# Cross attention: x turned one turn early, queries between the two halves of the old scores, the first exponentials ahead of the squares

**Profile.** One profiled execution on the slowest core, in us unless ns is written; L12 is line 12 of the kernel. 1 busy time (PEld: TensorE's weight loads), 2 busy tenths in 40 slices (PEclk: granted clock), 3 DMA queues, 4 the chain that ended last, 5 costly groups with the idle time before them and its releaser, 6 DMA issues.

```text
span 734.1 us, 11432 instructions
## 1 busy us (share of the span) xinstructions
PE 598.5 (82%) x4062; PEld 482.3 (66%) x4068; DVE 430.6 (59%) x952; ACT 250.8 (34%) x736; POOL 304.1 (41%) x380
## 2 busy tenths in 40 slices
PE   2899798886999299995498898898998888887363
PEld 1777677665977156554387787787886766765362
DVE  5899999945844022224455555565564676775545
ACT  2333233213332033321053253252345456556020
POOL 0346666643524720005756776775672111111101
PEclk9999999988999789998789999999999998898677
DMA  7150000620031522423000000000000000000001
GB/s 245 50 181 21 15 15 17 238 101 1 2 141 58 196 84 94 137 93 130 0 16 15 1 16 14 1 15 2 1 1 8 9 8 17 9 1 2 0 1 57
DMA packets 20535, 36.96 MB, mean 50 GB/s; under 512 B 2784, under 2 KB 17536, under 8 KB 19584
## 3 DMA queue, kind: packets, MB, share of 16 engines
q1 hardware_dynamic: 15840, 28.53, 11.7%
q0 software_dynamic: 1536, 4.20, 1.7%
q10 hardware_dynamic: 3104, 3.52, 1.4%
HBM read 27.03 MB, written 9.20 MB: 49 GB/s over the span
## 4 chain that ended last, share of the span: by engine, by line
issue 39%; PE 21%; POOL 18%; POOLq 12%; ACT 3%; DVE 3%; DMA 2%; DVEq 1%; SPq 0%; ACTq 0%
PE PS L1707 4%; PE PS L1807 4%; POOLq L642 4%; POOL WK L643 4%; POOL WK L278 3%; ACT WK L1409 2%; PE PS L1728 2%; PE PS L1833 2%; POOL slots_dram L593 2%; POOLq L542 2%; PE PS L1791 2%; POOL X L501 2%; POOL shift L524 2%; PE PS L1726 1%; POOLq L523 1%
## 5 line engine op out<-in xcount | busy, mean ns | idle before, releaser
L1226 ACT ACTIVATE WK<-PS 128x256 f32<-128x256 f32 (+4 forms) x160 | 64.6, 443 | 90.6 <-PE PS L1728 16.7
L1409 ACT ACTIVATE WK<-PS,nmx 128x64 f32<-128x64 f32 (+1 forms) x128 | 41.6, 348 | 92.4 <-DVE nmx L1094 92.2
L1791 PEld LDWEIGHTS PS<-XT,big 128*128 128x128 f32 x512 | 60.6, 195 | 8.3 <-DVE WK L1086 3.1
L1791 PE MATMUL PS<-XT,big 128*128 128x128 f32 x512 | 64.8, 281 | 1.2 <-DVE WK L1086 0.4
L1547 PE MATMUL PS<-WK,const 128*128 128x256 f32 x256 | 59.7, 394 | 3.1 <-DVE WK L798 3.1
L1547 PEld LDWEIGHTS PS<-WK,const 128*128 128x128 f32 x256 | 50.8, 199 | 12.4 <-issue 4.9
L1833 PE MATMUL PS<-big,WK 128*128 128x256 f32 x256 | 56.7, 380 | 0.7 <-ACT WK L1226 0.7
L1807 PE MATMUL PS<-WK 128*128 128x128 f32 (+1 forms) x256 | 38.5, 311 | 21.4 <-POOL WK L643 21.4
L1833 PEld LDWEIGHTS PS<-big,WK 128*128 128x128 f32 x256 | 48.1, 190 | 7.6 <-ACT WK L1226 1.5
L1807 PEld LDWEIGHTS PS<-WK 128*128 128x128 f32 x256 | 37.0, 226 | 24.1 <-POOL WK L643 14.0
L497 POOL TENSOR_TENSOR ve<-mv,const 128x1 f32<-128x1 f32 x16 | 3.2, 200 | 111.0 <-DVE mv L698 111.0
(11 more groups left out here) (277 smaller groups left out, 1369.0 us busy)
## 6 DMA issues: line engine op xcount, KB each, us to landing
gu_w<-in_gu_w SPq DMA_DIRECT2D x1, 3528.0 KB, 11.1
slots_dram<-gu_w ACTq DMA_DIRECT2D x1, 2944.0 KB, 10.8
WK<-slots_dram SPq DMA_DIRECT2D x23, 128.0 KB, 2.1
tiles_dram<-WK SPq DMA_DIRECT2D x23, 128.0 KB, 1.7
WK<-taps_dram SPq DMA_DIRECT2D x16, 128.0 KB, 2.9
WK<-in_expert_down_w SPq DMA_DIRECT2D x1, 2048.0 KB, 7.7
big<-in_wq SPq DMA_DIRECT2D x1, 2048.0 KB, 7.6
big<-in_wo SPq DMA_DIRECT2D x1, 2048.0 KB, 7.9
```

Of the source, the lines that this page charges most:

```text
L1226: return act.activation(dst, src, ACT.Copy)
L1409: last = act.activation(weights(i)[:, n * w:(n + 1) * w], PS[:, k, n * w:(n + 1) * w], ACT.Exp, bias=nmx[:, b % 2, h:h + 1], scale=D1 ** - ...
L1791: last = pe.matmul(item_ps(2 + i)[:, n * T:(n + 1) * T], wq[:, k, c:c + D1], XT[:, b % 2, k, :], start=(k == 0), stop=(k == KC - 1))
```

**Starting point.**

| | before |
|---|---|
| median of 3 runs (lowest, highest) | 731.44 us (731.01, 736.47) |
| the profiled execution's own time, its span | 736.15 us, 734.1 us |
| busy in the span: PE, DVE, ACT, POOL | 598.5, 430.6, 250.8, 304.1 us |
| 588.2 to 602.3 us, one turn: PE, DVE, ACT busy | 12.05, 10.38, 8.20 us |
| granted TensorE clock in that turn | 0.88 |
| 575 to 672 us: DVE waited for ACT before the first reduction of `normalise_qk` | 14.2 us in 7 waits, longest 2.2 |

**Computes.**

```python
# x (8, 128, 256), context (8, 128, 256), 32 heads of 8 channels
q = rmsnorm(x @ Wq.T, per head)
k = rmsnorm(context @ Wk.T, per head)
v = context @ Wv.T
o = softmax(q @ k.T / sqrt(8)) @ v            # per head
x = layernorm(x + o)
...
```

**Change tried.** Three things are moved, in the order of instructions alone. TensorE now turns x for the item to come (`coming`) at the end of a turn, ahead of the transposes of the new queries and keys, and ScalarE copies it there, ahead of the transposed queries. TensorE's queries of the new item stand between the first and the second half of the old scores. ScalarE's squares of the new item stand between the first four and the last four exponentials of the old.

```diff
@@ ScalarE
             def turn(new, old):
+                if old:
+                    exponentials(*old, 0)
                 if new and new != (0, 0):
-                    xt_copy(*new, "E")
                     squares(*new)
                 if old:
-                    exponentials(*old, 0)
                     exponentials(*old, 1)
                     copy_oT(*old)
+                if new and new != (PAIRS - 1, 1):
+                    xt_copy(new[0] + new[1], 1 - new[1], "E")
                 if new:
                     copy_qT(*new)
@@ TensorE
             def turn(new, old, coming):
-                if new and new != (0, 0):
-                    turn_x(*new, 4, "E")
-                    cross_queries(*new)
                 if old:
                     pe.wait_ge(S["E_qT_sb"], nth(*old))
                     pe.wait_ge(S["E_kT_sb"], nth(*old))
                     scores(*old, 0)
+                if new and new != (0, 0):
+                    cross_queries(*new)
+                if old:
                     scores(*old, 1)
                     heads_out(*old, 0)
                     heads_out(*old, 1)
                     transpose_o(*old)
                 if coming:
                     context_keys_values(*coming)
+                    turn_x(*coming, 4, "E")
                 if new:
                     transpose_qk(*new)
 
             context_keys_values(0, 1)
+            turn_x(0, 1, 4, "E")
             pe.wait_ge(stats, 4 * B)
```

**Forecast.** The prediction took VectorE's loop to bound each cross attention turn: 9.1 us of gap growth over seven turns plus 0.4 at the first turn gave +9.5, so 731.4 + 9.5 = 740.9 us, range 737.0 to 744.0.

**Effect.** New time over old: 1.0219, so slower.

| | before | after |
|---|---|---|
| median | 733.42 us (731.01 to 736.47, 4 runs) | 749.52 us (747.09 to 752.48, 4 runs) |
| ratio, 95% interval | | 1.0219 (1.0159 to 1.0279) |
| profiled execution's own time, its span | 736.15, 734.1 us | 747.09, 745.1 us |
| busy PE, DVE, ACT, POOL | 598.5, 430.6, 250.8, 304.1 us | 594.9, 431.1, 251.6, 304.0 us |

A forecast was written before the change was run, and what follows sets the result against it.

The forecast's parts named there:

- The loop runs through VectorE though TensorE is the fullest engine: Cross attention's seven turns: each is VectorE's own work, about 11.7 us, plus one gap, though TensorE is fullest.
- The new gap: VectorE's wait from key copy to new normalisation after the change: 0.56 + about 2.0 + 0.91 = 3.47 us.
- The old gap: VectorE's idle time before the change, from key copy to new normalisation: 2.16 us in each turn.
- The forecast growth: Gap of 3.47 against 2.16 us: 1.3 us more in each of seven turns, 9.1 us.
- The entry: TensorE's transposes of x now precede the first turn's query and key transposes, where VectorE waits: perhaps 0.4 us more.
- TensorE itself ends its turn earlier, and waits: TensorE would finish its turn sooner and wait for VectorE at the new item's transposes; no size given.
- the sum: Gap growth of 9.1 us over seven turns plus 0.4 us at the first turn, +9.5 us in all.
- The base of the sum: Time of the kernel before the change, taken as 731.4 us, to which 9.5 us were added.
- The forecast rival: TensorE's stream binds the turn, which loses some 1 us: about 724 us; faster by over 1% got 0.04.
- That gains nothing by itself: Taking x's transposes, their eviction and the queries' wait out of VectorE's gap gains nothing, as squares must follow four exponentials.

The follow-up runs named there:

- the second profile: The changed kernel run once more without an edit, beside the run with added transposes: 747.23 us, ratio 1.0193 to the kernel before.

**Why the prediction was right in its direction and too small in its size.**

The main cause of the 16 us: the squares were put behind four exponentials of the old item, and these cannot start before VectorE has copied the old item's keys. That makes 9.9 us of it; the clock of TensorE, which fell for longer and where VectorE waits for it, adds 3.7 us in one profiled execution and 5.3 in another. So VectorE, whose in-order loop sets the length of each of the seven turns, stands idle for 3.43 us between its key copy and its next normalisation, where it stood idle for 1.94 to 2.16. With two exponentials ahead and the queries first, the idle time was 2.45 us in every turn and the kernel took 736.9 us; with four ahead and the queries first, 3.43 us in six turns and 746.1 us; with none ahead and the queries still between the scores, 2.78 us and 741.8 us. Most turns are VectorE's 11.7 us of work plus that idle time: 13.64 us before (11.7 + 1.94), 14.15 with two exponentials ahead (11.7 + 2.45), 15.13 in the changed kernel at full clock (11.7 + 3.43).

Point by point:

- "The loop runs through VectorE though TensorE is the fullest engine": right. VectorE's busy time in the cross attention was 73.4 us before and 73.9 after, and the stretch of the turns grew by 13.65 us with its waits, from 101.76 to 115.41. The Trainium skill, Perfetto Trace Analysis, section "Identifying the Most-Contended Engine", uses occupancy to find the engine to optimise, and for TensorE warns that its busy share does not show how close it is to its roofline. Occupancy alone would name TensorE here, 82% of the span against VectorE's 59%. This case's waits go the other way: in the changed kernel TensorE waited for VectorE's last write of the new item 1.0 to 2.3 us in each of six turns and 4.2 us in the seventh, and in the kernel before only once, 1.6 us, in the last.
- The new gap, VectorE's idle time in a turn, forecast as 0.56 us from the key copy to the first exponential, 2.0 for four exponentials and 0.91 for squares, value copy and hand-over, 3.47 in all: right, measured 3.43 in five turns of seven.
- The old gap, taken as 2.16 us in all seven turns: slightly off. It was 2.11 to 2.16 in three and 1.93 to 1.95 in four. The forecast growth was 9.1 us; at full clock it was 7 x 3.43 - 14.2 = 9.8.
- The entry, x's transposes ahead of the first turn, forecast as 0.4: measured 0.2 (4.21 against 3.99 us from the end of the last write to the first key copy).
- "TensorE itself ends its turn earlier, and waits": right, but the sum gives this wait no price, and that is the step that failed. The sum took TensorE's pieces of the chain at the speed they had before, and has no term for the clock. In the kernel before the clock stood at half in each turn too, but for some 3 us in the output matmuls, under VectorE's normalisation, and cost next to nothing: turns of 13.64 us, 11.7 of work and 1.94 idle, had it in them. In the changed kernel it also stood at half for 6 to 10 us at a time, across the transposes, scores and queries that VectorE waits for: the queries took 2.07 us instead of 1.13, the gap 4.14 instead of 3.43, and such a turn 16.0 to 16.6 us instead of 15.13. That was two turns and the exit in one execution, and four turns and the exit in another. With 24 needless transposes added in TensorE's wait of each turn, which shortened it from 2.27 to 0.93 us in the turn read, the mean clock of the stretch rose from 0.87 to 0.98, no turn was long, and the stretch shrank from 115.4 to 111.7 us. The missed term is thus 3.7 to 5.3 us beside a forecast of 9.5. In the Trainium skill, TensorE: Matmul & The Clock Gate, Part 1, the slow clock is the default state and activity releases it; this run, where added work raised the clock, agrees.
- The base of the sum, 731.4 us, was the median of three executions of a kernel that spreads from 731 to 736; with a fourth it was 733.4. Of the 8.6 us by which 740.9 fell short of 749.5, 2.0 are this and no part of the mechanism, and 6.6 are growth: 16.1 instead of 9.5.
- The forecast rival, TensorE's stream bound and some 724 us, did not happen in the changed kernel. A time near it came when x alone was turned early, 727.4 us, 1.1% faster than before, but by the other mechanism: VectorE's gap went down to 0.76 to 0.98 us. "That gains nothing by itself" was meant of the whole change, and there it holds; as a statement on turning x early it would have been wrong.

What is accounted for: 9.9 us of order at full clock and 3.7 us of clock make the 13.65 us between the two profiled stretches. The medians differ by 16.1 us in one comparison (interval 11.7 to 20.5) and by 15.7 in the other; the 2 us or so above 13.65 stay open. The larger share of the clock in the second profile would cover most of them, but no run splits the time of the unprofiled executions, which spread over 5 us in either kernel.

The two costly moves do not add up. Each is a path between the same two events, VectorE's key copy and its next normalisation, both with the squares and the value copy at their end: through scores and queries (2.78 us) and through scores and four exponentials (3.43). The longer one counts and hides the other, so undoing either alone gives back 7.7 us (the squares ahead of all exponentials again) or 3.4 us (the queries ahead of the scores again, not clear of the spread), and undoing both gives 22 us.

**What to carry to other kernels.**

In a staggered loop find the engine whose own order closes the loop, and price a reordering by the paths between its last output and its next input: the longest path counts, the others hide. Work of the old item put ahead of the new item's squares cost time here, two exponentials less than four, because it waits itself for what that engine did last. A change that makes TensorE wait more can cost a second time through its clock, so look at where in the turn the clock is low, and not only at its mean: the means here were 0.88 and 0.87.

**What the runs showed of the hardware.**

With almost the same mean granted clock, 0.88 and 0.87, the low stretches were seven of some 3 us, harmless, in one order; in the other, two of some 3 us, two of 7 and 10 us across work that VectorE waits for, and one that began 6.7 us ahead of the stretch's end and outlasted it. In the two profiles of the changed kernel each long one began during TensorE's wait for VectorE's last write (1.0 to 4.2 us) or within 1.3 us behind it. That wait is not needed for it: with the squares ahead of all exponentials three low stretches were over 6 us long, though TensorE waited for that write only 0.7 us in all. The second profile of the changed kernel had them in other turns. An added 1.5 us of bf16 transposes of the identity in each turn, useless and in a place where TensorE would wait, made the kernel some 4 us faster by the medians (intervals overlapping) and the profiled stretch 3.7 us shorter; the mean clock over the whole execution was 0.926 to 0.937 in four executions with them and 0.901 to 0.918 in eight without.
